# Transformer chain on one core: blocks without a GpSimd drain, B's weights loaded by GpSimd, and 17 smaller zero transfers one step later

## What was changed

`CLEAR_BLOCKS` is halved, so that the zeros are 17 transfers (16 of 1024 KB) and not 9; they are issued in steps 1 to 3 at `v` = 3, 7, ..., 23 and no longer in steps 0 to 2 at `v` = 1, 9, 17. The four loads of `w13` move from steps 3 to 6 to steps 4 to 7. The block of each stage is opened with `no_gpsimd_drain=True`. In f1 GpSimd, which had nothing to do there, issues the eight loads of B's weights and waits for them, in place of ScalarE.

```diff
-CLEAR_BLOCKS = 16
+CLEAR_BLOCKS = 8
...
-        block = ctx.enter_context(nc.Block())                       # in attention_a, attention_b, ffn_experts, combine_and_store
+        block = ctx.enter_context(nc.Block(no_gpsimd_drain=True))
...
-                if 3 <= t <= 6 and v == 3:
-                    e = (t - 3) * 8
+                if 4 <= t <= 7 and v == 3:
+                    e = (t - 4) * 8
                     nc.scalar.dma_start(g.w13[:, e:e + 8], ...).then_inc(g.w13_loaded, 16)
-                if 0 <= t <= 2 and v in (1, 9, 17):
-                    clear_slots(act, g, zeros, t * 3 + v // 8)
+                n = (t - 1) * 6 + v // 4
+                if 1 <= t <= 3 and v % 4 == 3 and n < CLEARS:
+                    clear_slots(act, g, zeros, n)
...
-            if load_next:
-                load_next(nc.scalar)
             for t in range(BLOCKS + 1):
...
-            if wait_next:
-                wait_next(act_e)
+
+        if load_next:
+            @block.gpsimd
+            def _(pool):
+                load_next(nc.gpsimd)
+                wait_next(pool)
```

More of the change, by code:

```diff
@@ L1172, in attention_b @@
         router, route, prepare = Router(nc, g, m, ready), Route(nc, g, Memory(nc, ctx, "b_route"), ps_s[:, 0]), PrepareB(nc, m, w, ps_s, (ps_t, ps_w))
-        block = ctx.enter_context(nc.Block())
+        block = ctx.enter_context(nc.Block(no_gpsimd_drain=True))
         def free(eng, work):
```

## The computation

```python
x = x + _L0_attn_a_ref(_layernorm(x), Wq, Wk, Wv, Wo)              # 32 heads of 8, 8 key heads, rope, causal
x = x + _L0_ffn_ref(_layernorm(x), norm_w, gate_w, w13, w2, ...)   # 32 experts, top 4 of a softmax, plus a shared expert
x = x + _L0_attn_b_ref(_layernorm(x), wq_a, wq_b, wkv_a, wkv_b, wo) # 16 heads of 128, latent keys, no mask
x = x + _L0_ffn_ref(_layernorm(x), norm_w, gate_w, w13, w2, ...)
# in _L0_ffn_ref, per expert e, over the rows routed to it:
#   gu = buf[e] @ w13[e];  g, u = split(gu);  eo[e] = (silu(g) * u) @ w2[e]
#   token += sum over its 4 experts of weight * eo row, and the shared expert
```

## Where the time went without the edit

| | |
|---|---|
| median of 3 executions (lowest, highest) | 1349.42 us (1349.12, 1350.55) |
| profiled execution: own time, span | 1346.96 us, 1345.2 us |
| busy: PE, DVE, ACT, POOL | 1068.6, 841.3, 672.2, 574.0 us |
| zeros, 8 transfers of 2048 KB, issue to landing (median) | 8.3 us |
| row sends of A, issue to landing (median) | 2.6 us |
| row sends of B, issue to landing (median) | 2.5 us |

### Profiler output for the unedited kernel

One profiled execution on the slowest core, in us unless ns is written; L12 is line 12 of the kernel. 1 busy time (PEld: TensorE's weight loads), 2 busy tenths in 40 slices (PEclk: granted clock), 3 DMA queues, 4 the chain that ended last, 5 costly groups with the idle time before them and its releaser, 6 DMA issues. The chain is left out here.

```text
span 1345.2 us, 23817 instructions
## 1 busy us (share of the span) xinstructions
PE 1068.6 (79%) x6796; PEld 792.7 (59%) x6796; DVE 841.3 (63%) x2524; ACT 672.2 (50%) x1891; POOL 574.0 (43%) x709
## 2 busy tenths in 40 slices
PE   4587999999734999957999999999999549999200
PEld 2243555554314999934767777777777339999200
DVE  4455788877433766636777877878665348666333
ACT  2144677767412444425767777677776314444000
POOL 3023457666650000044466677676457320000476
PEclk8678999999956999978999999999999759999655
DMA  3776544441416555411010111111000225555344
GB/s 109 217 228 199 164 118 133 134 152 39 172 63 192 172 167 174 157 55 41 12 33 21 36 44 36 40 41 39 10 24 33 94 74 168 172 170 172 99 124 121
DMA packets 121070, 142.85 MB, mean 106 GB/s; under 512 B 14512, under 2 KB 110640, under 8 KB 119792
## 3 DMA queue, kind: packets, MB, share of 16 engines
q1 hardware_dynamic: 78192, 77.99, 19.5%
q0 software_dynamic: 12288, 33.57, 7.9%
q10 hardware_dynamic: 30464, 29.79, 7.0%
HBM read 76.02 MB, written 65.14 MB: 105 GB/s over the span
## 5 line engine op out<-in xcount | busy, mean ns | idle before, releaser
L1624 PE MATMUL f_experts_ps_g<-f_experts_rows_t,f_experts_stage 128*128 128x128 f32 x1536 | 205.8, 278 | 7.8 <-ACT f_experts_rows_t L1650 7.6
L1624 PEld LDWEIGHTS f_experts_ps_g<-f_experts_rows_t,f_experts_stage 128*128 128x128 f32 x1536 | 189.1, 194 | 9.0 <-ACT f_experts_rows_t L1650 8.0
L1203 POOL TENSOR_SCALAR g_w<-g_w,b_share 128x256 f32<-128x256 f32 x128 | 133.3, 1041 | 115.6 <-DVE b_share L1477 113.7
L1343 ACT ACTIVATE g_w<-b_ps_s,b_peak 128x256 f32<-128x256 f32 x256 | 119.1, 471 | 108.5 <-DVE b_peak L1484 107.5
L946 DVE TENSOR_REDUCE a_row_max<-a_ps_m 128x2 bf16<-128x512 f32 (+1 forms) x192 | 129.7, 684 | 61.5 <-PE a_ps_m L719 60.4
L847 ACT ACTIVATE a_probs<-a_ps_s 128x512 f32<-128x512 f32 x192 | 113.7, 603 | 88.0 <-PE a_ps_s L687 87.6
L1196 POOL DMA_INDIRECT b_got<-results,g_slot_out x64 | 69.0, 1078 | 192.3 <-ACT b_weights_q_scale L1078 179.6
L1737 POOL DMA_INDIRECT store_got<-results,g_slot_out x64 | 63.9, 999 | 183.4 <-PEq L1755 164.2
L654 POOL TENSOR_SCALAR_AFFINE_SELECT a_probs<-a_probs 128x512 f32<-128x512 f32 x128 | 85.6, 676 | 113.8 <-ACT a_probs L847 113.3
L1242 PE MATMUL b_ps_s<-b_k_t,b_weights_q_t 128*128 128x256 f32 x512 | 133.6, 383 | 0.0
L1650 ACT COPY f_experts_rows_t<-f_experts_ps_t 128x256 f32<-128x256 f32 x192 | 71.3, 372 | 122.8 <-PE f_experts_ps_t L1615 89.3
(11 more groups left out here) (290 smaller groups left out, 2390.6 us busy)
## 6 DMA issues: line engine op xcount, KB each, us to landing
f_experts_rows<-slots_in SPq DMA_DIRECT2D x192, 128.0 KB, 2.1
results<-f_experts_res SPq DMA_DIRECT2D x192, 128.0 KB, 1.9
slots_in<-a_zeros ACTq DMA_DIRECT2D x8, 2048.0 KB, 8.3
g_w<-a_scratch SPq DMA_DIRECT2D x48, 192.0 KB
g_w<-in_w ACTq DMA_DIRECT2D x4, 2048.0 KB, 9.3
g_w<-in_w SPq DMA_DIRECT2D x6, 1024.0 KB, 9.7
a_scratch<-a_parts_t SPq DMA_DIRECT2D x8, 512.0 KB, 3.2
a_k_t<-a_scratch SPq DMA_DIRECT2D x72, 32.0 KB
```

What stands on the lines that cost most here:

```text
L1203: nc.gpsimd.tensor_scalar(probs[:, n % PROBS, 0], probs[:, n % PROBS, 0], share[:, n % SMALL, 0:1], None, ALU.mult).then_inc(p_scaled, 1)
L1343: last = nc.scalar.activation(probs[:, n % PROBS, c], ps_s[:, n % 2, c * T:(c + 1) * T], ACT.Exp, bias=peak[:, n % SMALL, c:c + 1], accum_ ...
L1624: last = nc.tensor.matmul(ps_g[:, j % 2, half * P:(half + 1) * P], stage[:, j % STAGES, k, half * INNER:(half + 1) * INNER], rows_t[:, j % ...
```

## Expected

Blocks run one after another, so time taken out of a seam, or out of a TensorE stall in attention A's steps, comes off the end. The terms 12 + 7 + 8 = 27 us gave 1322 us, range 1312 to 1334.

## Measured

New time over old: 0.9775, so faster.

The changed kernel took 1319.36 us (median of 4 executions, 1318.07 to 1321.33), against 1349.99 us (1349.12 to 1350.75) for the kernel before on the same chip: ratio 0.9775, 95% interval [0.9758, 0.9792], 30.6 us less. The profiled execution took 1318.07 us with a span of 1316.4 us, 28.8 us under the span before. (The profiled execution before took 1346.96 us and was 3.0 us under its median, the one after 1.3 us under; so differences of spans come out a little smaller than those of medians.)

What follows compares the result with a forecast made beforehand.

Steps and rivals of the forecast that it cites:

- the weights: Start of f1: without ScalarE's eight DMA issues its first copy follows the row load by 2.70 us, not 14.72; 11 to 12 us.
- the drain: Seams before f1 and f2, after GpSimd's last send: no drain takes 3.5 to 4 us off each, 7 together; other seams nothing.
- the zeros: Attention A, steps 0 to 3: moving the zero transfers out of step 0 shortens TensorE's waits, net 8 us.
- an engine meeting: Seams before f1 and f2: engines meeting without a drain should need some 1.5 us, an estimate, beside landing of about 2.5.
- about half: Attention A, step 0: this share of TensorE's 15.25 us query wait is the natural scratch trip; 7 us taken as gain.
- The start of step 1: Attention A, beginning of step 1: 4 us gained once step 0 is free of zeros.
- 5 MB: Attention A: zeros now falling into step 3, with zeros beside late key and query loads in steps 1 to 3; 3 us back.

## Afterwards

### Why the prediction was right

In words: the prediction summed 12 us for the weights, 7 for the drain and 8 for the zeros, 27 in all, and gave 1322 us; measured were 1319.36 us, 30.6 less than before. The parts, run one at a time on the kernel before, took 1337.87 (weights), 1337.36 (drain) and 1336.59 us (zeros and `w13`) against 1349.11. By their spans that is 9.5, 10.0 and 9.5 us less than 1345.2, together 29.0, where all three at once took 28.8 off. By the medians it is 11.2, 11.8 and 12.5, together 35.5, against 30.6. Each part is uncertain by some 4 us (the intervals of the ratios are 0.9892 to 0.9944, 0.9888 to 0.9946 and 0.9879 to 0.9943), so the parts add up as far as the runs can tell, and an overlap of a few microseconds isn't excluded.

**Weights: mechanism right, size too large.** The prediction took ScalarE's eight issues for the cause of the late first copy in f1 and expected the copy 2.70 us after the row load, as in f2. With the weights moved alone it came after 4.87 us, from 14.72. The 12 us were 9.8: the weights' bytes still share the DMA engines with the first rows. With the loads held back until eight blocks were transposed the copy came after 2.94 us, so that 2 us is theirs. The prediction also let the rest of f1 hide the loads; f1 ran 1.5 us longer in the changed kernel, but 1.4 us longer too with the zeros moved alone, so that isn't put down to the loads. The Trainium skill, "DMA: Bandwidth & Descriptors", section "Issuing engines are not separate DMA queues", says that transfers from the scalar, sync and gpsimd engines run on the same 16 DMA engines and interleave. These traces agree: in the held-back kernel the DMA share reached 1.04 at 355 GB/s while TensorE waited 2.14 and 3.90 us for rows that came from another queue.

**Drain: mechanism right, size too small.** It was priced at 3.5 to 4 us for each of the two seams that follow GpSimd's sends, and at nothing for the others. The 1.5 us that the prediction left for an engine meeting came from no row; the runs bear it out, as 4.02 us less the sends' landing of about 2.5. With only the drain left out, last send to first row load before f1 took 4.03 us, from 9.37; in the changed kernel the two seams gave back 5.3 and 3.9 us, 9.3 in place of 7. All eight traces agree: these two seams took 9.36 to 9.39 and 7.76 us with the drain, and 4.02 to 4.03 and 3.82 without. The stretch from f2's first copy to the end stayed at 243.4 against 243.3 us. Why the seam before f1 paid 1.4 us more for its drain than the other isn't shown.

**Zeros: the net about right, its parts wrong.** The prediction took 7 us in step 0, as "about half" of the 15.25 us wait for the first queries. That wait only fell to 12.22 us, and step 0 gave 3.7 us by its scratch stores: most of the wait stays with no zeros in the step. The prediction had two 2 MB transfers ahead of those queries; only one was, and the second was issued at 43.24 us, with the last of the six query loads. The start of step 1 was priced at 4 us and gave 5.0. Then 3 us were taken back for steps 1 to 3 and the "5 MB" that fall into step 3; it is four transfers of 1 MB and one of 128 KB, while a 2 MB load of `w13` leaves the step. Step 2 gave 2.4 us more, and in step 3 the interval between scratch stores is 36.38 us after and 36.39 before. In two other traces with the old schedule, in which TensorE's granted clock was 1.00 throughout the interval and not 0.83 in its first 10 us, it was 34.8 us, so a cost of up to 1.6 us isn't excluded there. In sum A ended 11.1 us earlier, where 8 net were expected. With three traces of either schedule it ended at 395.5 to 397.9 and at 385.3 to 389.7 us, 9.2 apart on average, so it isn't shown that 8 was too small; the net came near by errors that offset, which is luck.

**What made the zeros pay** was taken for their place alone. 1 MB transfers left in steps 0 to 2 gave 1350.31 us (ratio 1.0011, no gain); 2 MB transfers moved to steps 1 to 3 gave 1346.55 us (2.5 less); both together 1336.59 us (12.5 less). Moving the 2 MB transfers frees step 0 and the start of step 1, 8 us, but alone puts a third step's loads in their way: TensorE's waits for row maxima were then 8.12 and 5.61 us, and with 1 MB transfers in the same steps 5.62 and 0.32. The smaller transfers were also issued at other units of a step, so their size and their places within the step aren't told apart; that moving them by one step at the same units gains little is shown. TensorE's waits on DMAs in A's first steps sum to 28.8 us before and 19.7 after. Across the four schedules, sums of 19.0 to 21.0 go with an end of A at 385.3 to 389.7 us, and sums of 27.6 to 32.2 with 395.5 to 402.2; within a group the order doesn't hold.

The main cause of the 30.6 us is therefore three waits on the path, at different places: ScalarE held by DMA issues at the start of f1 (9.8 us), the GpSimd drain in two seams (9.3 us), and TensorE's waits on query and maxima transfers beside bulk zeros in A (9.1 us less of them, A 11.1 us shorter; TensorE's mean clock to A's end was 0.89 after and 0.88 before, and how much of the other 2 us is the clock isn't separated). With the 1.5 us that f1 took longer they make up the 28.8 us between the two profiled spans. What the prediction got right is the three places and the total; the weights were sized too large and the drain too small, the parts of the zeros were wrong both ways, and these errors offset each other.

### What to carry to other kernels

An engine that computes should not issue a run of large DMAs just before its first work on the path; look for an idle time that ends on "issue" and compare it with the same stage where the issues are absent. A bulk transfer is placed by what short loads will be asked for while it runs: try the place and the size together, since each alone may show little, as here. Loading the 3.8 MB of weights at the start of the pipeline was 5 us cheaper here than waiting for it to run smoothly.

### What the runs showed of the hardware

- Issuing the same eight transfers (the weights of B) took ScalarE, in the kernel before, 6.50 us for one of them (0.4 KB, right behind one of 2 MB) and 5.36 us for another, and GpSimd 1.2 us at most. The 2 MB landed after 13.8 us either way. The wait on ScalarE's queue thus wasn't for the bytes that it was asking for. SP's queue shows the like: six query loads took 7.49 us to issue beside a 2 MB transfer of ScalarE's and 2.61 without it.
- Halving the zero transfers didn't shorten the waits beside them where as many bytes were issued in each step: in the old steps their median landing fell from 8.0 to 5.9 us, but TensorE's first wait for row maxima rose from 5.48 to 10.65 us (one trace each; the second one's execution was 4.2 us over its median, and the units of issue differ).
- The same attention A ended at 397.9, 396.1 and 395.5 us in three kernels that don't differ in it, and with the new schedule at 386.8, 385.3 and 389.7, so a claim on A below some 4 us needs more than one trace. Part of this is the granted clock: one step took 36.4 us with a clock of 0.83 in its first 10 us and 34.8 us at 1.00 throughout, by the same program.
- A GpSimd drain at the end of a block cost 5.3 and 3.9 us where GpSimd had just sent rows by indirect DMA, and nothing that the traces show at the other ends of blocks.
